# Recurrence layer: exps 3 and 4 ahead of the squares, moments and new x1 in another place, the values copied by ScalarE and their present product on GpSimd

## The diff under test

The values are copied to a tile `v` by ScalarE once, two passes ahead, and both readers take them from there; the present product is a GpSimd instruction. ScalarE makes exps 3 and 4 in front of the squares, and applies the third norm a pass later, at the end. VectorE takes the third norm's moments in the pass after, in front of the recurrence, and the moments of the next x and of the new x1 at the end of the pass. GpSimd runs the second power between the two halves of `past`. `out3` has two buffers.

```diff
+        v = sb("v", [C, TOK])
-        out3 = sb("out3", [P, TILES, C])
+        out3 = [sb(f"out3_{i}", [P, TILES, C]) for i in range(2)]
 # gpsimd
+                def past(b, n):
+                    if n == 1:
+                        pool.wait_ge(v_moved, b + 1)
+                        pool.tensor_tensor(now_v[:, :], exps[:, 3, :], v[:, :], ALU.mult).then_inc(now_v_done, 1)
+                    entered, passed, total = ((denom, past_1, sum_1), (numer, past_v, sum_v))[n]
+                    pool.wait_ge(exps_done, 4 * b + 4)
+                    pool.wait_ge(scans, 3 * b + 1 + 2 * n)
+                    pool.tensor_tensor(passed[:, :], exps[:, 2, :], entered[:, 0:TOK], ALU.mult)\
                         .then_inc(past_done, 1)
...
+                    pool.tensor_tensor(total[:, :], passed[:, :], (exps[:, 3, :], now_v[:, :])[n], ALU.add)\
+                        .then_inc(sums_done, 1)
...
+                def body(b):
+                    after = SEQS - 1 - b
+                    if b >= 1:
+                        norm_3.take_power(pool, b - 1)
+                    if after >= 1:
+                        past(b + 1, 0)
+                    if after >= 2:
+                        first.second_power(pool, b + 2)
+                    if after >= 1:
+                        past(b + 1, 1)
+                    if b >= 2:
+                        add(b - 2)
+                    if after >= 3:
+                        norm_x.take_power(pool, b + 3)
+                    if after >= 1:
+                        norm_1.take_power(pool, b + 1)
+                    if after == 1:
+                        r.norm.take_power(pool, 0)
                     if after == 0:
                         r.split_x(pool, 0, 0)
                         r.norm.take_power(pool, 1)
 # scalar
+                def move_v(b):
+                    act.wait_ge(kvr_done, 3 * b + 2)
+                    if b >= 1:
+                        act.wait_ge(now_v_done, b)
+                    act.activation(v[:, :], v_bank[:, :], ACT.Copy).then_inc(v_moved, 1)
-                        if after >= 1 and f in (1, 2):
-                            exponent(b + 1, f + 1)
-                    if not start:
-                        apply_3(b - 1, second)
...
                     gate_g(b)
-                    squares(b, after)
+                    if after >= 1:
+                        exponent(b + 1, 2)
+                        exponent(b + 1, 3)
+                    squares(b)
                     if after >= 2:
                         first.scale_xs(act, b + 2)
                         first.move_xT(act, b + 2)
+                    if b >= 1:
+                        apply_3(b - 1)
+                    if after >= 2:
+                        move_v(b + 2)
                         gate_r(b + 2)
 # vector
-                    dve.tensor_tensor(enter_v[:, :], exps[:, 1, :], v_bank[:, :], ALU.mult).then_inc(scans, 1)
+                    dve.wait_ge(v_moved, b + 1)
+                    dve.tensor_tensor(enter_v[:, :], exps[:, 1, :], v[:, :], ALU.mult).then_inc(scans, 1)
-                    dve.wait_ge(exps_done, 4 * b + 4)
-                    dve.tensor_tensor(now_v[:, :], exps[:, 3, :], v_bank[:, :], ALU.mult).then_inc(now_v_done, 1)
...
-                def body(b, after=3):
+                def moments_1(b):
                     add_x1(b)
                     dve.wait_ge(x1_done, b + 1)
                     norm_1.take_moments(dve, b, lambda t: x1[:, t, :])
+
+                def moments_3(b):
+                    dve.wait_ge(out3_done, 2 * b + 2)
+                    norm_3.take_moments(dve, b, lambda t: out3[b % 2][:, t, :])
+
+                def body(b):
...
                         clip(b + 1, 2)
                         clip(b + 1, 3)
+                    if b >= 1:
+                        moments_3(b - 1)
                     if after >= 2:
                         first.second_variance(dve, b + 2)
                     if after >= 1:
                         recurrence(b + 1)
-                    if after >= 3:
-                        first.take_moments(dve, b + 3)
-                    if after >= 1:
                         output(b + 1)
...
                     add_ffn(b)
-                    dve.wait_ge(out3_done, 2 * b + 2)
-                    norm_3.take_moments(dve, b, lambda t: out3[:, t, :])
+                    if after >= 3:
+                        first.take_moments(dve, b + 3)
+                    if after >= 1:
+                        moments_1(b + 1)
```

More of the change, by code:

```diff
@@ L1692, in rwkv_layer @@
         now_v_done = sem("now_v_done")
+        v_moved = sem("v_moved")
         past_done = sem("past_done")
@@ L1718, in _ @@
             def _(pool):
[L1719 to L1722, removed]
-                        .then_inc(past_done, 1)
[L1724 to L1732, removed]
+                def past(b, n):
[6 more added lines that the diff above has]
+                    pool.tensor_tensor(passed[:, :], exps[:, 2, :], entered[:, 0:TOK], ALU.mult)\
+                        .then_inc(past_done, 1)
+                    if n == 1:
+                        pool.wait_ge(now_v_done, b + 1)
+                    pool.wait_ge(past_done, 2 * b + n + 1)
+                    pool.tensor_tensor(total[:, :], passed[:, :], (exps[:, 3, :], now_v[:, :])[n], ALU.add)\
+                        .then_inc(sums_done, 1)
                 def add(b):
@@ L1737, in add @@
                     pool.tensor_tensor(xs_, xs_, yn[:, :, :], ALU.add).then_inc(x_added, 1)
-                def body(b, start=False, after=3):
-                    norm_1.take_power(pool, b)
+                def body(b):
[16 more added lines that the diff above has]
+                        r.norm.take_power(pool, 0)
                     if after == 0:
@@ L1743, in body @@
                         r.norm.take_power(pool, 1)
-                    if after >= 2:
-                        first.second_power(pool, b + 2)
-                    if after >= 1:
-                        past(b + 1)
-                    if not start:
-                        add(b - 1)
-                    if after >= 3:
-                        norm_x.take_power(pool, b + 3)
-                    norm_3.take_power(pool, b)
                 first.second_power(pool, 1)
-                past(0)
+                past(0, 0)
+                past(0, 1)
                 norm_x.take_power(pool, 2)
-                body(0, start=True)
-                for b in range(1, SEQS - 3):
+                norm_1.take_power(pool, 0)
+                for b in range(SEQS):
                     body(b)
[L1760 to L1764, removed]
+                add(SEQS - 2)
+                norm_3.take_power(pool, SEQS - 1)
                 add(SEQS - 1)
@@ L1781, in move_x2T, with squares @@
                                    bias=w["b2"][:, :]).then_inc(xn2T_done, 1)
-                def squares(b, after):
+                def squares(b):
                     for f in range(FCH):
-                        if after >= 1 and f in (1, 2):
-                            exponent(b + 1, f + 1)
                         n = b * FCH + f
@@ L1791, in squares @@
                         act.activation(square[:, f, :], relu[:, f, :], ACT.Square).then_inc(square_done, 1)
-                        if after == 0 and f == 0:
+                        if b == SEQS - 1 and f == 0:
                             r.exponents(act, 0)
@@ L1797, in gate_g, with apply_3 @@
                     act.activation(tanh_g[:, :], x1_bank[:, :], ACT.Tanh, scale=0.5).then_inc(tanh_g_done, 1)
-                def apply_3(b, first=False):
-                    if not first:
+                def apply_3(b):
+                    if b >= 1:
                         act.wait_ge(x_added, b)
-                    norm_3.apply(act, b, lambda t: yn[:, t, :], lambda t: out3[:, t, :])
-                def body(b, start=False, second=False, after=2):
-                    if not start:
-                        apply_3(b - 1, second)
+                    norm_3.apply(act, b, lambda t: yn[:, t, :], lambda t: out3[b % 2][:, t, :])
+                def body(b):
+                    after = SEQS - 1 - b
                     if after >= 2:
@@ L1827, in _ @@
                 first.scale_xs(act, 1)
+                move_v(0)
                 gate_r(0)
@@ L1831, in _ @@
                 first.move_xT(act, 1)
+                move_v(1)
                 gate_r(1)
-                body(0, start=True)
-                body(1, second=True)
-                for b in range(2, SEQS - 2):
+                for b in range(SEQS):
                     body(b)
-                body(SEQS - 2, after=1)
-                body(SEQS - 1, after=0)
                 act.wait_ge(front.filled, 3)
@@ L1952, in recurrence @@
                                            ALU.mult, ALU.add).then_inc(scans, 1)
-                    dve.wait_ge(kvr_done, 3 * b + 2)
```

(16 more changed lines are left out.)

## The program it belongs to

```python
def wkv(w, u, k, v):                 # a scan over the tokens
    w = -jnp.exp(w)
    def step(carry, kv_t):
        aa, bb, pp = carry
        kt, vt = kv_t
        ww = u + kt
        p = jnp.maximum(pp, ww)
        e1, e2 = jnp.exp(pp - p), jnp.exp(ww - p)
        y = (e1 * aa + e2 * vt) / (e1 * bb + e2)
        ww2 = pp + w
        p2 = jnp.maximum(ww2, kt)
        e1b, e2b = jnp.exp(ww2 - p2), jnp.exp(kt - p2)
        return ((e1b * aa + e2b * vt, e1b * bb + e2b, p2), y)
    ...
xn = layer_norm(x, ln1_g, ln1_b)
...                                  # k, v, sr from xn mixed with the token before
x = x + (sr * wkv(time_decay, time_first, k, v)) @ Wo.T
xn2 = layer_norm(x, ln2_g, ln2_b)
...                                  # xk2, xr2 from xn2 mixed with the token before
kf = jnp.square(jax.nn.relu(xk2 @ Wk_ffn.T))
x = x + jax.nn.sigmoid(xr2 @ Wr_ffn.T) * (kf @ Wv_ffn.T)
```

## The kernel as it stood

| what | value |
|---|---|
| time, median of 3 runs | 943.62 us (937.04 to 946.2) |
| profiled execution, own time | 943.07 us |
| its span | 941.1 us |
| busy share of the span: PE, DVE, ACT, POOL | 79%, 74%, 52%, 45% |
| busy us from 540 to 564: PE, DVE, ACT, POOL | 19.28, 20.93, 13.10, 11.76 of 24.00 |

### One profiled run, no edit

How to read it: one execution, slowest core, us unless ns; L and a number is a source line. 1 busy time by engine, 2 the same in 40 slices (tenths; PEclk the granted TensorE clock), 3 DMA queues, 4 the chain that set the end, 5 groups by cost and what they waited for, 6 DMA issues and landing times. The chain is left out here.

```text
span 941.1 us, 17584 instructions
## 1 busy us (share of the span) xinstructions
PE 743.6 (79%) x5888; PEld 534.5 (57%) x5888; DVE 695.7 (74%) x1933; ACT 490.1 (52%) x955; POOL 427.4 (45%) x455
## 2 busy tenths in 40 slices
PE   3497889897846587888657778886599999999993
PEld 1265666675635476676434445554466666666672
DVE  5565887778745988878478888888567787778862
ACT  4243655554533243434335554554487767777771
POOL 7433555555544622223234444443354555445552
PEclk8799999999976799879779998897799999999997
DMA  5414333222040000000000000000000000000003
GB/s 143 92 35 84 70 71 60 55 54 49 5 129 0 1 1 1 0 0 1 0 1 0 1 1 0 1 1 1 1 1 0 1 1 1 0 0 0 1 1 89
DMA packets 31640, 22.47 MB, mean 24 GB/s; under 512 B 6302, under 2 KB 30540, under 8 KB 31564
## 3 DMA queue, kind: packets, MB, share of 16 engines
q1 hardware_dynamic: 31564, 21.50, 10.5%
HBM read 6.41 MB, written 2.10 MB: 9 GB/s over the span
## 5 line engine op out<-in xcount | busy, mean ns | idle before, releaser
L1283 POOL TENSOR_TENSOR re_weighed_low<-re_weighed,re_weighed_high 128x512 fp32r<-128x512 f32 x64 | 86.6, 1354 | 109.3 <-ACT re_weighed_high L1343 107.5
L265 POOL TENSOR_SCALAR_AFFINE_SELECT at_probs<-at_probs 128x512 f32<-128x512 f32 x128 | 81.3, 638 | 103.9 <-ACT at_probs L360 102.8
L580 DVE TENSOR_REDUCE at_neg_max<-bank 128x4 f32<-128x512 f32 x128 | 86.0, 686 | 55.8 <-PE bank L451 54.8
L360 ACT ACTIVATE at_probs<-bank 128x512 f32<-128x512 f32 x128 | 75.8, 595 | 93.0 <-PE bank L477 92.8
L1476 DVE TENSOR_TENSOR re_weighed<-re_hidden,bank 128x512 f32<-128x512 f32 x120 | 81.5, 684 | 57.0 <-ACT re_hidden L1331 44.1
L1331 ACT ACTIVATE re_hidden<-bank,b 128x512 f32<-128x512 f32 x128 | 87.7, 685 | 32.6 <-PE bank L858 30.5
L1343 ACT ACTIVATE re_weighed_high<-re_weighed 128x512 fp32r<-128x512 f32 x120 | 75.3, 628 | 28.2 <-DVE re_weighed L1476 27.2
L1414 PE MATMUL bank<-re_weighed_high,re_high_w 128*128 128x512 f32 x128 | 72.6, 567 | 2.8 <-DVE re_weighed_low L1283 2.4
L856 PE MATMUL bank<-rer_x_high,high_w 128*128 128x512 f32 x128 | 55.5, 433 | 7.9 <-PEq L1715 7.9
L446 PE MATMUL bank<-at_mask,ident_bf 128*128 128x512 bf16 x128 | 51.2, 400 | 12.1 <-DVE at_neg_max L580 8.2
L477 PE MATMUL bank<-at_q_rows,at_k_rows 128*128 128x128 bf16 x512 | 49.6, 221 | 6.3 <-DMA at_q_rows<-at_max_partsT 5.4
(11 more groups left out here) (315 smaller groups left out, 2048.2 us busy)
## 6 DMA issues: line engine op xcount, KB each, us to landing
at_q_rows<-at_q SPq DMA_DIRECT2D x48, 128.0 KB
at_k_rows<-at_k SPq DMA_DIRECT2D x48, 128.0 KB
out<-x_tokens SPq DMA_DIRECT2D x1, 2048.0 KB, 8.7
w<-in_L_ffn_eW SPq DMA_DIRECT2D x2, 960.0 KB
at_q_rows<-at_max_partsT SPq DMA_DIRECT2D x48, 8.0 KB, 2.2
x_tokens<-in_L_attn_x SPq DMA_DIRECT2D x1, 256.0 KB, 2.8
gate<-in_L_ffn_experts_gate SPq DMA_DIRECT2D x1, 256.0 KB, 9.7
up<-in_L_ffn_experts_up SPq DMA_DIRECT2D x1, 256.0 KB, 11.2
```

The costliest lines, as they stand in the source:

```text
L265: pool.affine_select(out=slot, in_=slot, compare_op=ALU.is_ge, fill=0.0, base=0, pattern=[[0, GROUP], [1, P]], channel_multiplier=-1)\
L360: act.activation(probs[:, n % PROBS, :], key_bank[u % 2][:, :], ACT.Exp, scale=SCALE)\
L580: dve.tensor_reduce(neg_max[:, t, g * GROUP:(g + 1) * GROUP], score_bank[u % 2][:, :].rearrange("p (j k) -> p j k", k=P), AX.X, ALU.max, n ...
L1283: engine.tensor_tensor(weighed_low[:, s, :], source[:, i % HIDDEN, :], weighed_high[:, s, :].bitcast(FP32), ALU.subtract).then_inc(done, 1)
```

## Forecast, written ahead of the run

It took GpSimd's chain from exp four to bound a pass. Five passes were to give 3.5 us, the last two some 2.5, the first and last to give 2 back: net 4 us, 939.5 us, range 929 to 946.

## Timing with the edit

Slower: a run takes 0.68% more time than it did.

| | before | after |
|---|---|---|
| time, median | 943.62 us (937.04 to 948.55, 7 runs) | 949.71 us (944.78 to 950.95, 7 runs) |
| ratio to before, 95% interval | 1 | 1.0068 (1.0039 to 1.0097) |
| profiled execution, own time | 943.07 us | 944.78 us |
| its span | 941.1 us | 943.1 us |
| busy share: PE, DVE, ACT, POOL | 79%, 74%, 52%, 45% | 78%, 74%, 53%, 47% |

The change makes the kernel 0.7% slower. The two profiled executions differ by only 1.7 us of their own time, because the traced one of after is the shortest of its seven: in it what runs ahead of the recurrence's passes was quicker (the first x1 is added at 480.48 us, before at 483.96). So the two traces are compared from there on. The stretch from VectorE's first add of x1 to its last one holds seven passes; the stretch from there to the first product of the next layer holds the last pass and the hand-over.

What follows compares the result with a forecast made beforehand.

Steps and rivals of the forecast that it cites:

- GpSimd's chain becomes the path: In each pass GpSimd's work from exp four to the sum of values sets the time, so the naive 3.0 us isn't gained.
- exp four: ScalarE's last exp of a pass, now following the gate's tanh, was to end at 545.4 us and start GpSimd's five products.
- The second power beside the inverse: GpSimd's second power, moved beside VectorE's reciprocal, was to take near 1.01 us instead of 1.85, 0.8 less.
- Five products of 1.28 us, and a product of 0.69 behind them: GpSimd's five instructions from exp four, 1.28 us each, then VectorE's product, which waits for them and begins at about 553.7.
- the first five passes: Passes of the recurrence before the last two; 0.7 us less was taken for each, 3.5 us in all.
- The two lighter passes: The last two passes, with less work on GpSimd, were to give some 2.5 us more.
- The edges: First and last passes, with one more product and the third norm ahead of the next layer's start, were to cost 2 us.

## Afterwards

### Why the prediction was wrong

It said 939.5 us, 4 us less; measured were 6 us more (ratio 1.0068). The main cause: with the values read from their bank and the product back on VectorE, the new order kept, the kernel took 936.7 us where the kernel before took 941.7 on the same chip (0.6% less), and the seven passes 162.5 us instead of 173.1. So the new order by itself gains 10.6 us in the passes, and the values' copy with GpSimd's product takes 11.5 us back. The passes come out 0.9 us longer, and the last pass adds 4.0.

**GpSimd's chain becomes the path: right, its start by luck.** The prediction said that the 0.69 us of product and the 2.31 us of wait taken from VectorE would not be gained, since GpSimd's chain of five instructions (its "five products") would set the pass from exp four on. The trace shows it: VectorE's 18.4 us of waits for the last exp turned into 19.2 us of waits for GpSimd's two sums. But in the third pass, the one that the trace was followed through, the chain doesn't start at exp four. It starts 0.87 us later, when VectorE's first scan ends, because the third norm's moments were put in front of that scan (it ends 11.70 us after x1, before 10.02). Exp four came 0.7 us earlier after the pass's x1 than forecast (11.0 instead of 11.7), so the start itself was missed by 0.2 us only.

**The second power beside the inverse: right.** Expected near 1.01 us instead of 1.85, it took 1.02.

**Five products of 1.28 us, and a product of 0.69 behind them: the step that failed.** The sum gave a pass 0.7 us less than 24.4, about 23.7; the third of the seven takes 25.68. GpSimd's first product and its sum of ones take 1.57 and 2.08 us instead of 1.27, and VectorE's product behind the chain 1.67 instead of 0.69: 0.30 + 0.81 + 0.98 = 2.09 us, in which one engine waits for the other to leave SBUF, against the 1.98 us that the sum was short. The kernel before held the sign of it: its second power took 1.85 us when it started inside a scan of VectorE, and powers of its size 1.01 elsewhere. The prediction used that row for one instruction and didn't ask what else would now run beside GpSimd. (The 24.4 us it started from were also the shortest of the first five passes before, whose mean is 24.95.)

Two of the three collisions come with the new order: with copy and product undone GpSimd's sum still took 2.07 us and VectorE's product 1.67. The third comes with the copy: while VectorE read the values from PSUM, GpSimd's first product took 1.27 us, and while it read them from SBUF, 1.57. With only the product put back on VectorE and the copy kept, the kernel took 943.5 us, 0.2% above the kernel before, and 5.9 of the 11.5 us in the passes came back. The other 5.6 are not all the copy's price in the changed kernel: 0.45 us a pass arise only because in that run VectorE's product reads the copy and holds GpSimd's second power off (1.46 us instead of 1.01). With GpSimd's add to x moved away from VectorE's product, that product fell to 0.69 us in every pass, but the add met two clips there (1.38 instead of 0.88 us) and only some 2 us were gained.

**The two lighter passes: mis-sized.** Expected 2.5 us less, they took 47.80 us instead of 48.33, 0.5 less. VectorE's product behind the sum met the add to x there too, and in the second of them the third norm's power, now ahead of the chain, met VectorE's first scan (1.85 us), so that the chain began 1.8 us behind that scan.

**The edges: mis-sized.** 2 us were set aside; the last pass alone took 4.0 more (33.4 us instead of 29.4 to the next layer's first product). The next layer's first moments came behind the last x1's, and the third norm's moments ahead of the router's logits, so ScalarE waited twice with the feed-forward part behind it. Two small VectorE pieces ahead of these logits also took 1.5 us more beside GpSimd's late add and product. With the order around the last pass put back alone the stretch took 30.0 us and the kernel some 3 us less.

The terms: -3.5 expected and +1.4 found for the first five passes, -2.5 and -0.5 for the next two, +2 and +4.0 for the edges. That makes +4.9; the medians give some 6, and the remaining 1 to 1.5 us isn't located (single executions of a kernel differ by more).

In the old order the copy and the product alone cost 4.3 us (946.1 against 941.8 by the medians): there the inverse hides most of the longer chain, but not the collision with the add.

### What to carry to other kernels

Before moving an elementwise product to an engine that looks idle, follow the chain that it joins: here GpSimd was busy under half of the time, but from the end of VectorE's first scan to the sum of values it was the path, and each instruction there counts in full. Where GpSimd works beside VectorE, list what VectorE runs in those microseconds and where its operands lie; moving an operand from PSUM to SBUF can turn a harmless neighbour into one that blocks. And price a reordered loop's last pass by itself, since what was put off to the next pass lands there.

### What the runs showed of the hardware

- VectorE and GpSimd queue for whole instructions in the pairs met here: scan with two SBUF inputs 1.23 us alone, 2.18 behind a GpSimd product; GpSimd sum 1.27 alone, 2.08 behind that scan; VectorE product 0.66 us with one input in PSUM, 1.69 with both in SBUF behind a GpSimd sum.
- Not every VectorE instruction blocks: beside the inverse of 3.35 us (one SBUF input) GpSimd's power and products keep 1.02 and 1.27 us. Clips of one SBUF input do meet it: a pair took 1.38 us beside the add, else 0.88.
